# Gating the state sums of two units with one VectorE operation in a recurrent-plus-experts kernel

**Profile.** The page is one execution under the profiler, slowest core; times in us unless marked ns, Lnnn a source line. Parts: engine busy times, 40 slices in busy tenths (PEclk is TensorE's granted clock), DMA queues, the critical chain, the costliest instruction groups (busy, mean ns, idle before and its releaser), DMA issues. The chain is left out here.

```text
span 529.5 us, 7039 instructions
## 1 busy us (share of the span) xinstructions
PE 443.4 (84%) x2192; PEld 323.5 (61%) x2192; DVE 490.3 (93%) x472; ACT 375.3 (71%) x809; POOL 423.0 (80%) x221
## 2 busy tenths in 40 slices
PE   6999986899879989989886698989769655765996
PEld 4857665556546757566656575767558544664764
DVE  3779789989989999999999989999999999999994
ACT  1565786577998756587999758676997756986550
POOL 1027539999949668899879989999889999899993
PEclk9998997999999999999997897999997877878999
DMA  8629402757237790436027500002005402200002
GB/s 268 268 76 392 190 10 110 230 218 268 91 132 267 288 355 25 163 136 246 15 57 278 202 4 0 21 0 81 20 22 171 147 22 59 59 2 0 22 21 78
DMA packets 21476, 66.38 MB, mean 125 GB/s; under 512 B 2784, under 2 KB 3040, under 8 KB 19264
## 3 DMA queue, kind: packets, MB, share of 16 engines
q1 hardware_dynamic: 18336, 57.02, 30.6%
q0 software_dynamic: 2256, 8.13, 4.3%
q10 hardware_dynamic: 848, 0.79, 0.5%
HBM read 53.74 MB, written 12.19 MB: 125 GB/s over the span
## 5 line engine op out<-in xcount | busy, mean ns | idle before, releaser
L538 POOL TENSOR_TENSOR st<-st,cb 128x1024 f32<-128x1024 f32 x127 | 297.8, 2363 | 40.5 <-DVE st L860 29.0
L860 DVE TENSOR_TENSOR_SCAN st<-dA,st 128x1024 f32<-128x1024 f32 x128 | 290.2, 2278 | 4.2 <-ACT dA L641 3.5
L641 ACT ACTIVATE dA<-dl,ch 128x255 f32<-128x255 f32 x512 | 212.5, 465 | 53.7 <-DVE st L860 53.6
L1067 PE MATMUL yp<-cst,st 128*128 128x128 f32 x1024 | 139.8, 293 | 19.1 <-POOL st L538 18.8
L1067 PEld LDWEIGHTS yp<-cst,st 128*128 128x128 f32 x1024 | 127.7, 153 | 30.0 <-POOL st L538 24.2
L849 DVE TENSOR_TENSOR st<-wp,bb 128x1024 f32<-128x1024 f32 x103 | 123.5, 1200 | 2.5 <-PE yp L1067 0.9
L1064 PE MATMUL mp<-shared,yd 128*128 128x256 f32 (+1 forms) x224 | 62.4, 433 | 4.2 <-DVE fg L1047 2.6
L1064 PE MATMUL mp<-wg,xnt 128*128 128x512 f32 x112 | 58.3, 666 | 3.4 <-ACT yd L764 2.5
L529 POOL TENSOR_TENSOR st<-wsb,bb 128x1024 f32<-128x1024 f32 x24 | 56.7, 2363 | 0.0
L1064 PE MATMUL mp<-shared,xgt 128*128 128x512 f32 x120 | 54.3, 596 | 0.9 <-DVE yr L1039 0.5
L1064 PEld LDWEIGHTS mp<-shared,yd 128*128 128x128 f32 x224 | 44.4, 205 | 15.8 <-issue 4.8
(11 more groups left out here) (129 smaller groups left out, 402.7 us busy)
## 6 DMA issues: line engine op xcount, KB each, us to landing
shared<-in_exp_w SPq DMA_DIRECT2D x15, 1024.0 KB, 5.3
bb<-bc_by_state SPq DMA_DIRECT2D x16, 512.0 KB, 4.7
cb<-bc_by_state SPq DMA_DIRECT2D x16, 512.0 KB, 6.0
tokens_by_expert<-xr POOLq DMA_DIRECT2D x1, 3840.0 KB, 14.4
fg<-tokens_by_expert SPq DMA_DIRECT2D x15, 256.0 KB, 5.6
ebr<-in_exp_b SPq DMA_DIRECT2D x15, 256.0 KB, 6.4
expert_rows<-yr SPq DMA_DIRECT2D x15, 256.0 KB, 2.2
shared<-in_x SPq DMA_DIRECT2D x8, 256.0 KB, 8.5
```

The source lines that it names most:

```text
L538: nc.gpsimd.tensor_tensor(st[:, q % R_STATE, :], st[:, q % R_STATE, :], cb[:, c * CW:(c + 1) * CW], ALU.mult).then_inc(cm_done, 1)
L641: last = nc.scalar.activation(dA[q % 2][:, n * STEPS + 1:(n + 1) * STEPS], dl[:, i % R_DELTA, 1:STEPS], ACT.Exp, scale=ch[:, j, at:at + 1])
L860: nc.vector.tensor_tensor_scan(st[:, q % R_STATE, :], dA[q % 2][:, :], st[:, q % R_STATE, :], 0.0, ALU.mult, ALU.add).then_inc(scan_done, 1)
L1067: return nc.tensor.matmul(o, src, ident, is_transpose=True, start=start, stop=stop, skip_group_check=True)
```

**Old kernel.**

| What | Value |
|---|---|
| median of 3 executions | 528.17 us (527.38 to 529.56) |
| the profiled execution's own time | 531.28 us |
| its span | 529.5 us |
| PE busy | 443.4 us (84%) |
| DVE busy | 490.3 us (93%) |
| ACT busy | 375.3 us (71%) |
| POOL busy | 423.0 us (80%) |
| mean granted TensorE clock | 0.929 |

**Reference program.**

```python
xn = layernorm(x)
u, gate = split(xn @ W_in.T)                     # 1024 channels each
u = silu(causal_conv4(u) + conv_b)
dt, Bm, Cm = split(u @ Wx.T, [32, 48])           # each RMS-normed
delta = softplus(dt @ Wdt.T + dt_bias)
# for each step t, with a state [batch, 1024, 16]:
state = exp(d_t * A) * state + (d_t * u_t) * B_t
y_t = sum_over_states(state * C_t)
y = (y + u * D_param) * silu(gate)               # the gate of this study
s = y @ W_out.T
g = silu(expert[argmax(xn @ gate_w.T + gate_b)](xn))
out = x + s * g
```

**Change tried.** Two consecutive units now fill the two halves of the PSUM bank of `ysum`, and one VectorE operation of 512 columns gates both. TensorE waits for the gate only ahead of an even unit, and ahead of the last unit. The last two units are still gated one by one, with 256 columns each. `ygt` takes the layout of the bank. The table of steps is another throughout, with the order within a step, the units whose product GpSimd makes (24 as before) and the steps of the loads of B.

```diff
-POOLED_UNITS = (3, 4, 5, 6, 7, 8, 10, 11, 12, 13, 14, 16, 17, 18, 19, 20, 21, 22, 23, 24, 26, 29, 30, 31)
-B_LOAD_AT = ((28, 27, 28, 30), (25, 26, 26, 27), (28, 25, 27, 29))
+POOLED_UNITS = (1, 4, 5, 7, 8, 10, 11, 12, 13, 14, 16, 17, 18, 19, 20, 21, 22, 23, 24, 26, 28, 29, 30, 31)
+B_LOAD_AT = ((26, 30, 28, 29), (27, 25, 29, 30), (25, 31, 26, 31))
 AT = {
...
-    "Y": (6, 10, 14, 17, 22, 25, 29, 34, 38, 43, 46, 49, 54, 58, 61, 66, 70, 74, 78, 81, 85, 90, 93, 98, 103, 106, 111, 114, 118, 122, 125, 127),
-    "B": (12, 20, 26, 35, 43, 53, 61, 69, 76, 83, 90, 102, 110, 115, 123),
-    "BA": (13, 21, 28, 36, 46, 54, 62, 69, 77, 84, 92, 105, 112, 115, 123),
...
+    "Y": (8, 17, 25, 34, 41, 49, 57, 66, 73, 82, 90, 98, 106, 114, 122, 126, 128),
+    "B": (12, 19, 26, 35, 43, 52, 61, 69, 75, 83, 91, 99, 110, 117, 122),
+    "BA": (13, 20, 29, 36, 44, 54, 65, 69, 76, 84, 99, 99, 111, 121, 124),
...
+    if kind == "Y":
+        return [(kind, i) for i in range(0, UNITS - 2, 2)] + [(kind, UNITS - 2), (kind, UNITS - 1)]
...
-        ygt = sb("ygt", [P, 2, TB, P])
+        ygt = sb("ygt", [P, TB, 2 * P])
...
-        ysum = yp[:, 0:TB * P].rearrange("p (t c) -> p t c", t=TB)
+        ysum = yp[:, :].rearrange("p (t c) -> p t c", t=TB)
...
                         b, j = divmod(i, JT)
-                        dve.wait_ge(nsum_done, CH * (i + 1))
+                        units = 2 if i < UNITS - 2 else 1
+                        dve.wait_ge(nsum_done, CH * (i + units))
                         dve.wait_ge(silu_g, b + 1)
                         if i >= 2:
                             dve.wait_ge(filled["B"], i // 2)
-                        nc.vector.tensor_tensor(ygt[:, i % 2, :, :], ysum, gt[:, b % 2, :, j * P:(j + 1) * P],
-                                                ALU.mult).then_inc(y_taken, 1)
+                        at = i % 2 * P
+                        nc.vector.tensor_tensor(ygt[:, :, at:at + units * P], ysum[:, :, at:at + units * P],
+                                                gt[:, b % 2, :, j * P:(j + units) * P],
+                                                ALU.mult).then_inc(y_taken, units)
...
             def sum_states(q):
                 i, c = divmod(q, CH)
+                half = i % 2 * P
                 if c == 0:
                     pe.wait_ge(ud_done, i + 1)
-                    if i:
+                    if i and (not half or i == UNITS - 1):
                         pe.wait_ge(y_taken, i)
-                    else:
+                    if i == 0:
                         pe.wait_ge(freed["G"], 2)
                     for tt in range(TB):
-                        flip(ysum[:, tt, :], ud[:, i % 2, tt * P:(tt + 1) * P], start=(tt == 0), stop=False)
+                        flip(ysum[:, tt, half:half + P], ud[:, i % 2, tt * P:(tt + 1) * P], start=(half == tt == 0), stop=False)
...
-                        last = flip(ysum[:, tt, :], st[:, q % R_STATE, at:at + P], start=False,
+                        last = flip(ysum[:, tt, half:half + P], st[:, q % R_STATE, at:at + P], start=False,
                                     stop=(c == CH - 1 and n == NC - 1))
```

More of the change, by code:

```diff
@@ L104 @@
     "XN": (25, 56, 88),
[33 rows of a table removed]
-}
-FIRST = ("UA", "OQ", "FG", "OA", "OP", "XP", "XR", "XM", "XN", "E", "RO", "O", "DP", "BE", "OM", "UC", "D", "SU",
-         "EV", "OF", "X", "CH", "G", "DE", "GA", "OL", "BL", "DW", "BA", "XT", "SC", "B", "U", "DM", "RT", "OR",
-         "Y", "DX", "XA", "XS", "RP")
[33 rows of a table added]
+}
+FIRST = ("E", "CH", "RT", "BL", "OQ", "XP", "OA", "DE", "G", "BE", "UC", "O", "OP", "D", "DP", "UA", "XR", "RO",
+         "OR", "GA", "RP", "XM", "SC", "OL", "XT", "DW", "OF", "SU", "XS", "FG", "B", "Y", "BA", "DX", "DM", "XN",
+         "EV", "U", "OM", "X", "XA")
 LAST = CHUNKS + SUM + 3
@@ L173, in tasks_of @@
         return [(kind, 1), (kind, 0)]
-    count = {"Y": UNITS, "B": PAIRS - 1, "BA": PAIRS - 1, "SG": BATCHES, "SF": BATCHES - 1, "SC": TT}.get(kind, 2)
+    count = {"B": PAIRS - 1, "BA": PAIRS - 1, "SG": BATCHES, "SF": BATCHES - 1, "SC": TT}.get(kind, 2)
     return [(kind, n) for n in range(count)]
@@ L1215, in _ @@
                                 at = h * STEPS + tt * P
-                                last = flip(m[:, at:at + P], ygt[:, h, tt, :])
+                                last = flip(m[:, at:at + P], ygt[:, tt, h * P:(h + 1) * P])
                     if t[0] == "O":
@@ L1232, in _ @@
                         for tt in range(TB):
-                            last = flip(last_pair[h][:, tt * P:(tt + 1) * P], ygt[:, h, tt, :])
+                            last = flip(last_pair[h][:, tt * P:(tt + 1) * P], ygt[:, tt, h * P:(h + 1) * P])
                     if t[0] in ("OP", "OR", "OQ", "OL"):
```

**Estimate beforehand.** The prediction took VectorE to bound the kernel from 75 to 515 us. From 528.2 us it took 2.0 us for paired gates and 0.5 us for fewer gate waits, giving 525.7 us, range 521.0 to 530.5.

**Effect.** The edit cost 0.59% of the run time.

The changed kernel takes 531.33 us (529.53 to 536.85, 20 executions), the kernel before 528.53 us (526.88 to 531.2, 20 executions, among them the earlier three). The ratio is 1.0059, with a 95% interval of 1.0036 to 1.0082: it is slower by 0.6%. (Ratios here are recorded with their intervals and can differ by 0.001 or so from the quotient of two medians.) Its profiled execution took 532.72 us, with a span of 530.9 us.

The account below looks back on a forecast made before the run.

Parts of the forecast that it names:

- VectorE bounds the kernel in its long middle: From 75 us to 515 us VectorE is busy for about 426 of 440 us, so it bounds the kernel there.
- Fifteen pairs save 2.0 us: On VectorE, fifteen paired gates of 512 columns cost 10.4 us instead of 12.4 us for 30 single gates: 2.0 us less.
- Fewer waits ahead of gates give 0.5 us: On VectorE, gates stood idle for 2.9 us in sum; with half as many, perhaps 0.5 us of that goes.
- the larger uncertainty: The refitted table moves many tasks by a step or two, with no work added; given no sign or size.
- The strongest way to the other side: Paired gates too early and later B loads give VectorE 6.6 us more waiting, near 532.3 us; slower by over 0.5%: 0.20.

**Why the prediction was wrong.**

The prediction had the changed kernel faster, at 525.7 us; it took 531.33 us. The main cause: the change has two parts of opposite sign, and the refitted table outweighs the pairing. With the paired gates alone, on the table of the kernel before, the kernel took 526.65 us against 529.5 us (ratio 0.9947, 0.9925 to 0.9969); with the new table alone and single gates it took 533.21 us (ratio 1.0068, 1.0043 to 1.0093); with both it is slower by 0.6% (531.33 against 528.53 us, 1.0059). The largest part of the table's loss that the traces show is VectorE held up by GpSimd in the routing, the short VectorE operations that give each token its row in its expert's tiles: 4.0 us. GpSimd's first softplus addition and its product with u were moved from step 5 to step 2 and the routing from step 6 to step 4, so that three operations of GpSimd fell on the routing. With the addition and the product moved by one step, from 2 to 3, 3.0 us of the hold-up went, the profiled span fell by 3.0 us (530.9 to 527.9 us), and the ratio fell to 1.0010 (0.998 to 1.004). By the ratios that is 0.0049 of the 0.0112 that the table costs with the pairs in place; of what is left, 0.0063 or an estimated 3.3 us, 1.0 us is the hold-up that stayed, and the cause of the rest is not shown.

Where the table's loss lies can be read from the starts of VectorE's scans. From the first scan to the sixteenth (a chunk has one scan, a unit four chunks) it is 72.9 us in the changed kernel (40.46 to 113.36 us), 68.1 us with the pairs on the old table (39.95 to 108.06 us) and 69.1 us with GpSimd's two tasks at step 3 of the new table (40.52 to 109.65 us). From there to the end it is 417.5, 418.0 and 418.3 us. The whole difference of 4.8 us between the first two spans (530.9 and 526.1 us) arises in those first sixteen chunks. There VectorE is busy for 67.83 us against 63.84 us, and these 4.0 us are the three routing operations; the other 0.8 us is idle time, and is not pinned to one entry.

Point by point:

- VectorE bounds the kernel in its long middle. Right: 3.0 us taken off three small operations of VectorE near 65 us still stood in the span at the end.
- Fifteen pairs save 2.0 us, as durations: 30 x 0.414 - 15 x 0.69 us. The mechanism was right, the term too large. A duration in the trace overlaps the next instruction. Start to next start, a single gate takes 0.33 us and a pair 0.60 us:

```profile
95.00 0.42 DVE L1034 TENSOR_TENSOR ygt<-yp,gt 128x256 f32<-128x256 f32 x1
95.33 2.28 DVE L860 TENSOR_TENSOR_SCAN st<-dA,st 128x1024 f32<-128x1024 f32 x1
```
```profile
92.29 0.68 DVE L1038 TENSOR_TENSOR ygt<-yp,gt 128x512 f32<-128x512 f32 x1
92.89 2.28 DVE L862 TENSOR_TENSOR_SCAN st<-dA,st 128x1024 f32<-128x1024 f32 x1
```

  The first fence is of the kernel before, the second of the changed kernel. The saving is 30 x 0.33 - 15 x 0.60 = 0.9 us; with the pairs on the old table VectorE's busy time fell by 1.1 us.
- Fewer waits ahead of gates give 0.5 us. Too small: with the pairs on the old table these waits fell from 2.9 to 1.1 us, and VectorE's idle time in all by 2.3 us. The two errors cancelled there, by luck: 2.5 us were forecast for the pairing and 2.85 us measured between the medians. On the new table the pairing's gain is not shown: the gates waited 2.9 us as before (1.5 us for pairs, 1.4 us for the last two), and the ratios with pairs and with single gates, 1.0059 and 1.0068, lie within each other's intervals.
- The refitted table was called the larger uncertainty, but given no sign and put into the sum at nothing. This is the step that failed. With the pairs in place the table cost 4.8 us between the profiled spans (526.1 and 530.9 us) and 0.0112 by the ratios, an estimated 5.9 us. Its largest term could be looked for: in the kernel before GpSimd stood idle for 8.29 us while VectorE routed, and the diff moved both the routing and GpSimd's two operations to earlier steps, by different amounts.
- The strongest way to the other side was put at 532.3 us, near the time that came, by another mechanism: paired gates that come too early and late loads of B. The gates waited 1.5 us for pairs in the changed kernel, the products with B waited 4.5 us, but no load of B is among what they waited for, and with the pairs alone the kernel became faster. The time agreed, the reason did not.

The Trainium skill, SBUF — State Buffer, § Who interferes with whom, says that a VectorE instruction with two SBUF inputs contends with a GpSimd instruction that reads SBUF. The Trainium skill, SBUF — State Buffer, § SBUF: two separate sides, adds that the one that starts second is blocked until the first has ended. The traces agree: the three routing operations, with both inputs in SBUF, end 0.03 to 0.12 us behind GpSimd's, and with one input in PSUM they took 0.17, 0.26 and 0.23 us. The first of these sections of the Trainium skill counts a cast and a tensor_scalar among those that can contend, where their operands meet its conditions, and says that a tensor_reduce does not on this chip. In the run with those inputs in PSUM, the cast took 1.01 us, the tensor_scalar 1.64 us (0.17 us each in the changed kernel), and the reduce, which ran beside GpSimd's product, 0.22 us.

Three runs bound what may be claimed. With the softplus addition and the product back at step 5 the collision was gone, but the product then queued behind the scatters, VectorE stood idle for 8.80 us ahead of the product with B that needs it, and the kernel took 541.86 us. With the routing's new entries put into the old table, with paired gates, the collision cost 4.1 us again, but new waits came with it and the kernel took 542.62 us. A table of this kind is no sum of its entries: the size of the loss holds for the new table only, and what remains of it beside the collision is open. The three routing operations were also made to read one operand each from PSUM, with the table untouched: they became short while GpSimd ran, but other operations of the routing became longer by 2.3 us, VectorE idled 4.04 us for decays, and the kernel took 531.69 us (ratio 1.0030, 1.0010 to 1.0049).

**What to carry to other kernels.**

When a diff also moves tasks between steps, price the moves: where VectorE bounds the kernel, see for each of its short operations what GpSimd does at the new place, before giving the move no sign. Take savings on a full engine from start to next start, not from durations: here 0.06 us saved per merged pair, not 0.14 us. Separate the two halves of a change: the pairing's 0.5%, measured on the old table, was not to be seen behind a table that cost twice as much.

**What the runs showed of the hardware.**

A VectorE operation of 128 x 8 elements took 1.16 us in place of 0.17 us behind one GpSimd operation; in the three routing operations all 4.0 us were counted as busy, not as idle, and no wait in the trace names them. A scan with two SBUF inputs (1.38 us in place of 0.29 us) and a copy from SBUF to SBUF (1.25 us in place of 0.22 us) were held up in the same way.
